# Attention and feed-forward layer: one batched softmax-rescaling chain per slot in place of four

## What was changed

The statistics of the four tiles of a slot lie 32 columns apart in one tensor. The small operations of the joining now treat all four tiles in one instruction each, through an access pattern with a step of 32. ScalarE takes one exponential per slot in place of four. The scaling of the large tiles stays as it was, and starts once the chain for all four tiles is done.

```diff
+            def sv(col, inner, bcast=False):
+                return bass.AP(STT, col, [[128, 128], [32, 4],
+                                          [0 if bcast else 1, inner]])
...
+                v.wait_ge(sex, sex_at[3])
+                if nP == 1:
+                    v.reciprocal(sv(19, 1), sv(4, 1))
+                    v.drain()
+                else:
+                    v.tensor_reduce(sv(8, 1), sv(0, nP), AX.X, ALU.min)
+                    v.drain()
+                    v.tensor_tensor(sv(10, nP), sv(8, nP, bcast=True),
+                                    sv(0, nP), ALU.subtract).then_inc(vdif, 1)
+                    scoc += 1
+                    v.wait_ge(sco, scoc)
+                    v.tensor_tensor(sv(20, nP), sv(14, nP), sv(4, nP), ALU.mult)
+                    v.drain()
+                    v.tensor_reduce(sv(18, 1), sv(20, nP), AX.X, ALU.add)
+                    v.drain()
+                    v.reciprocal(sv(19, 1), sv(18, 1))
+                    v.drain()
+                    v.tensor_tensor(sv(14, nP), sv(14, nP),
+                                    sv(19, nP, bcast=True), ALU.mult)
+                    v.drain()
                 for r_ in range(4):
                     rb = r_ * 32
-                    v.wait_ge(sex, sex_at[r_])
...
-                        v.tensor_reduce(STT[:, rb + 8: rb + 9], STT[:, rb: rb + nP],
-                                        AX.X, ALU.min)
-                        v.drain()
-                        v.tensor_scalar(STT[:, rb + 10: rb + 10 + nP],
...
-                        v.wait_ge(sco, scoc)
-                        v.drain()
-                        v.scalar_tensor_tensor(STT[:, rb + 10: rb + 10 + nP],
...
-                        v.reciprocal(STT[:, rb + 19: rb + 20],
-                                     STT[:, rb + 18: rb + 19])
-                        v.drain()
-                        v.tensor_scalar(STT[:, rb + 14: rb + 14 + nP],
...
                     if nP > 1:
-                        for r_ in range(4):
-                            rb = r_ * 32
-                            scoc += 1
-                            s.wait_ge(vdif, scoc)
-                            s.activation(STT[:, rb + 14: rb + 14 + nP],
-                                         STT[:, rb + 10: rb + 10 + nP],
-                                         AF.Exp).then_inc(sco, 1)
+                        scoc += 1
+                        s.wait_ge(vdif, scoc)
+                        s.activation(bass.AP(STT, 14, [[128, 128], [32, 4], [1, nP]]),
+                                     bass.AP(STT, 10, [[128, 128], [32, 4], [1, nP]]),
+                                     AF.Exp).then_inc(sco, 1)
```

More of the change, by code:

```diff
@@ L474, in v_finals @@
                 for r_ in range(4):
                     rb = r_ * 32
-                    v.wait_ge(sex, sex_at[r_])
-                    if nP == 1:
-                        v.drain()
-                        v.reciprocal(STT[:, rb + 19: rb + 20], STT[:, rb + 4: rb + 5])
-                        v.drain()
[L481 to L485, removed]
-                        v.drain()
-                        v.tensor_reduce(STT[:, rb + 8: rb + 9], STT[:, rb: rb + nP],
-                                        AX.X, ALU.min)
-                        v.drain()
-                        v.tensor_scalar(STT[:, rb + 10: rb + 10 + nP],
[L491 to L494, removed]
-                        scoc += 1
-                        v.wait_ge(sco, scoc)
-                        v.drain()
-                        v.scalar_tensor_tensor(STT[:, rb + 10: rb + 10 + nP],
[L499 to L503, removed]
-                        v.reciprocal(STT[:, rb + 19: rb + 20],
-                                     STT[:, rb + 18: rb + 19])
-                        v.drain()
-                        v.tensor_scalar(STT[:, rb + 14: rb + 14 + nP],
[L508 to L518, removed]
@@ new lines, in v_finals @@
+                    for p_ in range(nP):
+                        ins = v.tensor_scalar(
+                            PB[:, pb0 + r_ * S + p_ * 1024:
+                               pb0 + r_ * S + (p_ + 1) * 1024],
+                            PB[:, pb0 + r_ * S + p_ * 1024:
+                               pb0 + r_ * S + (p_ + 1) * 1024],
+                            STT[:, rb + (19 if nP == 1 else 14 + p_):
+                                rb + (20 if nP == 1 else 15 + p_)],
+                            None, ALU.mult)
@@ L520, in v_evacs @@
+                    ins.then_inc(vfin, 1)
             def v_evacs(gs):
```

## The computation

```python
def attn(x, qkv_w, qkv_b, out_w, out_b):
    q, k, v = heads(x @ qkv_w + qkv_b)
    scores = einsum('bhid,bhjd->bhij', q, k) + alibi_causal_mask
    p = softmax(scores, axis=-1)
    ctx = einsum('bhij,bhjd->bhid', p, v)
    return merge(ctx) @ out_w + out_b

def ffn(x):            # uint8 weights, (w - 128) * scale
    return (silu(x @ Wg.T) * (x @ Wu.T)) @ Wd.T

x = x + layernorm(attn(layernorm(x)))
x = x + layernorm(ffn(layernorm(x)))
```

## The kernel as it stood

| what | value |
|---|---|
| time, median of 2 runs | 9000.46 us (8886.2 to 9114.71) |
| the profiled execution's own time | 8892.17 us |
| its span on the slowest core | 8890.6 us |
| PE busy in the span | 6791.7 us (76%) |
| VectorE (DVE) busy | 2626.3 us (30%) |
| ScalarE (ACT) busy | 1673.4 us (19%) |
| in 2330 to 4780 us, inside the attention stage: PE, DVE, ACT busy | 1974.26, 1607.39, 719.87 us of 2450 |
| mean granted PE clock in that stretch | 0.63 |

### Its profile

One profiled execution on the slowest core, in us unless ns is written; L12 is line 12 of the kernel. 1 busy time (PEld: TensorE's weight loads), 2 busy tenths in 40 slices (PEclk: granted clock), 3 DMA queues, 4 the chain that ended last, 5 costly groups with the idle time before them and its releaser, 6 DMA issues. The chain is left out here.

```text
span 8890.6 us, 82502 instructions; the slowest of 8 cores (8766.7 to 8890.6 us)
## 1 busy us (share of the span) xinstructions
PE 6791.7 (76%) x30208; PEld 2725.1 (31%) x30208; DVE 2626.3 (30%) x5232; ACT 1673.4 (19%) x2574; POOL 729.1 (8%) x1231
## 2 busy tenths in 40 slices
PE   0076665839778777888878496999799879988997
PEld 0032232314222322322332242334233323333333
DVE  4300000010666666666666341110211011101101
ACT  6311110101223232223222161000100010001001
POOL 0000000000000000000000000015001400240024
PEclk9998887969666666666666698999899989999998
DMA  7922422071100000000000345545554645464545
GB/s 222 203 55 62 105 55 57 29 123 50 46 15 16 16 28 15 16 28 16 15 28 4 130 150 135 133 100 143 144 122 103 152 128 133 99 161 123 122 105 135
DMA packets 686308, 781.93 MB, mean 88 GB/s; under 512 B 235062, under 2 KB 636534, under 8 KB 659128
## 3 DMA queue, kind: packets, MB, share of 16 engines
q0 software_dynamic: 421216, 470.06, 21.6%
q1 hardware_dynamic: 264696, 306.59, 12.7%
HBM read 407.41 MB, written 117.44 MB: 59 GB/s over the span
## 5 line engine op out<-in xcount | busy, mean ns | idle before, releaser
L930 PE MATMUL d_pgu<-d_ha,d_wd 128*128 128x512 bf16 x4096 | 920.3, 388 | 22.7 <-DMA d_wd<-down_u 22.5
L892 PE MATMUL d_pgu<-d_l,d_wg 128*128 128x512 bf16 x4096 | 930.3, 380 | 0.0
L903 PE MATMUL d_pgu<-d_l,d_wu 128*128 128x512 bf16 x4096 | 928.6, 380 | 0.0
L420 PE MATMUL b_pspt<-b_id,b_pb 128*128 128x128 bf16 x5120 | 619.7, 286 | 206.8 <-DVE b_ptb L526 198.3
L1020 DVE TENSOR_SCALAR d_ua<-d_pgu,d_su 128x512 bf16<-128x512 f32 x256 | 192.3, 751 | 1783.3 <-PE d_pgu L903 1783.3
L234 PE MATMUL A2K_pa<-A2K_X,A2K_W 128*128 128x512 bf16 x1024 | 227.4, 383 | 585.0 <-DMA A2K_X<-ln1x_s 585.0
L234 PE MATMUL A2V_pa<-A2V_X,A2V_W 128*128 128x512 bf16 x2048 | 470.6, 393 | 219.4 <-DMA A2V_X<-ln1x_s 219.4
L832 POOL DMA_DIRECT2D d_wd<-down_u x1024 | 542.9, 571 | 750.7 <-PE d_pgu L930 729.2
L526 DVE COPY b_ptb<-b_pspt 128x512 bf16<-128x512 bf16 x1280 | 528.4, 423 | 233.8 <-PE b_pspt L420 227.8
L930 PEld LDWEIGHTS d_pgu<-d_ha,d_wd 128*128 128x128 bf16 x4096 | 404.5, 100 | 540.8 <-issue 94.3
L420 PEld LDWEIGHTS b_pspt<-b_id,b_pb 128*128 128x128 bf16 x5120 | 434.6, 123 | 414.9 <-issue 364.7
(11 more groups left out here) (160 smaller groups left out, 6216.2 us busy)
## 6 DMA issues: line engine op xcount, KB each, us to landing
d_wg<-gate_u POOLq DMA_DIRECT2D x64, 2048.0 KB, 9.7
d_wu<-up_u POOLq DMA_DIRECT2D x64, 2048.0 KB, 14.5
d_wd<-down_u POOLq DMA_DIRECT2D x1024, 128.0 KB, 2.3
a_xt<-x_seq SPq DMA_DIRECT2D x32, 1024.0 KB, 7.0
ln1x_s<-a_lnx SPq DMA_DIRECT2D x32, 512.0 KB, 8.0
a_xt<-x_own SPq DMA_DIRECT2D x16, 1024.0 KB, 7.0
A2K_Wf<-qkv_w POOLq DMA_DIRECT2D x16, 1024.0 KB, 12.4
k_s<-A2K_st SPq DMA_DIRECT2D x32, 512.0 KB, 2.6
```

The costliest lines, as they stand in the source:

```text
L420: ins = t.transpose(pspt[:, (tg % 2) * 1024 + r_ * 128: (tg % 2) * 1024 + (r_ + 1) * 128], PB[:, pb0 + r_ * S + tk * 128: pb0 + r_ * S + ( ...
L892: ins = t.matmul(psG, WG[:, (sxg % 2) * 8192 + hh * 512 + i * 128: (sxg % 2) * 8192 + hh * 512 + (i + 1) * 128], L3T[:, hh * 512:(hh + 1) ...
L903: ins = t.matmul(psU, WU[:, (sxg % 2) * 8192 + hh * 512 + i * 128: (sxg % 2) * 8192 + hh * 512 + (i + 1) * 128], L3T[:, hh * 512:(hh + 1) ...
L930: ins = t.matmul(psD[:, hm * 512:(hm + 1) * 512], WD[:, ((idg % 2) * 8 + ii) * 512 + hm * 128: ((idg % 2) * 8 + ii) * 512 + (hm + 1) * 128 ...
```

## Forecast, written ahead of the run

The prediction took VectorE's work at the end of each attention slot as the limit, with TensorE waiting. From 8886 us it took 215 us for gaps and 170 us for the clock: about 8500 us, range 8280 to 8730 us.

## On the chip

The kernel now needs 4.3% less time.

The change makes the kernel faster: ratio of the times after to before 0.957, 95% interval 0.9482 to 0.9658. The lowest times are 8873.06 us before (10 runs) and 8497.68 us after (12 runs).

What follows compares the result with a forecast made beforehand.

Steps and rivals of the forecast that it cites:

- The term of the gaps: Attention stage, slot ends: VectorE loses about 4.7 us a slot, closing 13.4 us of TensorE gaps a head, 215 us in all.
- The batched chain was put at 2.1 us: End of a slot, VectorE: one chain with one operation more, about 2.1 us, replaces four of 1.71 us.
- The forecast that gaps of 3.4 and 1.5 us would be left: Ends of two long slots: the 8.10 and 6.23 us TensorE gaps would shrink to about 3.4 and 1.5 us.
- The step that the fourth slot of a head gives nothing: Attention stage, fourth slot of each head: its end is hidden behind TensorE's own work, so the change gains nothing there.
- The term of the clock: Chunks after the gaps: clock may stay at 1.00, saving 0.8 us on each of 22 a head; 60% of 280 us counted, 170 us.
- The contrary case: Attention stage: clock stays at 1.2 GHz where TensorE is denser, its slower work fills the gaps; 8800 us (within 2%: 13%).

## Afterwards

### Why the prediction was right, and where its terms were off

**The main cause.** At the end of a slot (four tiles of 128 query rows) VectorE was the limit, and the change shortened its stretch there by 272 us in all. TensorE had filled its three score buffers and waited for ScalarE's exponentials, which waited for VectorE's next maxima; these waits fell from 275.5 to 24.2 us on the profiled cores, and the attention stage from 2704.6 to 2382.9 us (mean of 8 cores). With 24 tiny copies (5.73 us) put on VectorE behind each batched chain, the batching kept, the stage took 2703.4 us and the waits came back to 289.2 us. So it is VectorE's time in that place that counted, and not the exchanges with ScalarE or the batching as such.

**The time.** Predicted were 8500 us and 85% for faster by over 2%; the ratio of 0.957 (0.9482 to 0.9658) on the 8886 us that the prediction started from is 8504 us. That it came so near is luck. The two terms, 215 us for gaps and 170 us for the clock, both lie in the attention stage and make 385 us; the stage gave 322 us, and the other 60 us of the measured gain are not explained. One term was too small, the other too large.

**The term of the gaps** was 215 us, from 4.7 us saved in a slot. It measured 251 us of waits, or 238 us of TensorE's idle time as the mean of 8 cores. The batched chain was put at 2.1 us and took 1.78 us, since an operation on four tiles takes about as long as on one (160 against 157 ns for a reduce); the seams between chains and scalings went too, and a slot lost 5.6, 5.9 and 5.5 us. The forecast that gaps of 3.4 and 1.5 us would be left was wrong: it took one head, with gaps of 8.10, 6.23 and 4.04 us, for all. Over the stage the mean gaps, worked out from the timeline of one core, were 4.9, 6.6 and 5.9 us in the three places, and almost nothing was left of any.

**The step that the fourth slot of a head gives nothing** was right: there TensorE waited only 0.2 us for a score buffer before the change, and VectorE itself waits for TensorE's product with V before the context copy, 6.1 us in the median before and 7.3 us after.

**The term of the clock** was 170 us, on the step that the gaps keep the clock at 0.50 and that it might stay at 1.00 once they shrink. That step failed. What a clock can give back is busy time, and TensorE's busy time for the same products fell by 72 us between the two profiled cores (83 us as the mean of 8), with the mean clock of the stage at 0.67 in place of 0.63, and not by 170 us. After the change TensorE ran chunks of scores (one tile against 1024 keys) for 16 us without a gap, 8.00 of 8 us busy, at a granted clock of 0.50, which is 1.2 GHz. What held it there was the position bias product, which uses 2 of 128 rows: with the same product over 128 rows (126 of them zero) the changed kernel's mean clock was 0.90 and its stage 2043.5 us, 339 us less. The gaps had a part as well: with the 128 rows and without the batching the clock was 0.80. The Trainium skill, "TensorE: Matmul & The Clock Gate", section "What's actually happening", says that the clock is throttled by default and that activity, how busy TensorE (PE) has been, releases it. The trace agrees that the clock falls in a gap (before the change, from 1.00 to 0.50 in the 8.10 us gap that ended at 3311.43 us); it differs in that a TensorE shown as busy all the time stayed at 1.2 GHz, and the measurement decides.

**The contrary case** was that slower PE work fills the gaps and gives the gain back. It did not happen: the mean clock rose a little, and the stage is shorter by 322 us, more than the 251 us of waits that closed.

**What is left.** VectorE's work at the end of a slot is now off the critical path. With the large scalings left out as well, 246 us of VectorE work, the stage took 2364.5 us, 18 us less. Of the 322 us, 125 belong to the three exchanges with ScalarE that each slot of two or more phases of 1024 keys was spared (with four put back in place of one the stage took 2508.1 us) and 197 to the other small operations; 71 of the 125 us are longer busy time of TensorE for the same products, at a mean clock of 0.64 in place of 0.67, and 54 are its idle time.

**What stays open.** The interval of the whole time (304 to 460 us on 8886 us) holds the 322 us of the stage; whether other stages gained anything was not resolved. How a gap and the products of 2 rows act together on the clock is not settled either: chunks of the slots of one phase, where two of six products use 2 rows, ran at 1.00 (3320 to 3328 us after the change), and the clock fell in later slots, where chunks with two such products of four stand among them.

### What to carry to other kernels

Where an engine runs a chain of tiny dependent operations per tile while another engine's buffers are full, batch the chain over the tiles through the access pattern: the price is per instruction (157 ns for one tile, 160 ns for four) and per exchange (0.63 us), and the gain lasts until the other engine's waits are used up. Read those waits over the whole stage and not from one head. And where TensorE is shown fully busy at half clock, look at how many rows its products use before blaming gaps.

### What the runs showed of the hardware

- Chunks in which two of four or two of six products fill only 2 of 128 rows ran at 1.2 GHz with TensorE 8.00 of 8 us busy. The same columns over 128 rows, mostly zeros, gave a mean clock of 0.90 in place of 0.68 (2520 to 4460 us) and saved 339 us of a 2383 us stage.
- Transposes ran at either clock: in the changed kernel with the wider bias product, 64 TensorE instructions in 8 us, 5.60 us busy, at 1.00 (3248 to 3256 us), and 54 in 8 us, 6.50 us busy, at 0.50 throughout (3372 to 3380 us).
- A round trip from VectorE to ScalarE and back for one tiny exponential costs 0.63 us, of which VectorE idles 0.40 us.
